# A graph attention layer on one core: the four PSUM copies of ScalarE's step move ahead of its relus, its exponentials between them

## The chip, the core and the metric

One core of a Trainium2 chip runs the whole layer in one launch. The metric is the device time of that launch in microseconds. Of the core's engines, PE (TensorE) multiplies and transposes, DVE (VectorE) does statistics, masks and the softmax's pieces, ACT (ScalarE) does relus, exponentials and copies out of PSUM, POOL (GpSimd) issues gathers, and SP issues plain DMAs. Each engine runs its own instructions strictly in the order of the program; semaphores make one engine wait for another.

## The reference

```python
h0 = relu(layernorm(x))                       # x: 50000 x 128, 50000 edges sorted by destination
h = (h0 @ W_node.T).reshape(N, 4, 32)
e = (edge_attr @ W_edge.T).reshape(E, 4, 32)  # edge_attr: 50000 x 64
att = sum(concat([h[src], h[dst], e], -1) * a, -1)
att = where(att > 0, att, 0.2 * att)
m = maximum(segment_max(att, dst), 0)
ex = exp(att - m[dst])
denom = segment_sum(ex, dst) + (E - deg)[:, None] * exp(-m)
out = x + segment_sum((ex / denom[dst])[:, :, None] * h[src], dst)
```

## The kernel before

The sorted edges are cut into 32 chains, each walked in windows of at most 128 edges, 14 windows a chain. A **round** takes one window of all 32 chains, and a **step** takes 4 of these windows: 8 steps a round, 112 steps in all (`STEPS`). Step t is numbered within its round as g = t mod 8. Every engine has a loop over steps, unrolled, whose step t works on several steps of the data at once, at fixed distances. Written as name(step of the data), the order on each engine in its step t is this:

- **POOL**: gather(t), four indirect DMAs that fetch 128 source rows each into `xs` (L757). xs has five slots (`XS`), so gather(t) waits until the source relus of step t-5 are done. At g = 2 two more indirect DMAs fetch the windows of a coming round (L744, L747).
- **DVE**: statistics(t) of the source and node rows (L978, L984), a row mask (L991), means(t), which writes `negmean` (L998); then outputs(t-19), which adds the sums in PSUM to x (L1004) and waits for PE's sums(t-19); then a mask (L1012) and the weighted rows `v` of t-17 (L1018). Between these stand the small pieces of the round before: at g = 2 `tgt` (L1049), which waits for PE's products of the round's last step, at g = 4 `z_a` (L1074), which waits for PE's 96 small matmuls, at g = 5 `mfwd` (L1093), which waits for a PE transpose, at g = 7 `sfwd` (L1111), which waits for the exponential `ex` of ACT.
- **ACT**: the source relus rs(t) and the node relus rn(t), four instructions each, which need means(t); at g = 6 the exponentials `em` and `ex` of the round before; then four copies out of PSUM: `hs`(t-3), `efT`(t-1), `rsT`(t-1), `rnT`(t-1).
- **PE**: at g = 3 the 96 small matmuls (L1394); products(t-2) (L1350, L1354); sums(t-18) (L1321), which need `v`; h(t-2) (L1331), which needs the copies hs(t-3), efT(t-1) and rsT(t-2), since the first two free the banks of `p_h`; the edge transposes(t) into `p_h` (L1338); the transposes of the source rows(t) (L1361), which need rs(t), and of the node rows(t) (L1366), which need rn(t). `p_src` and `p_node` have one buffer each.

After step 111 the loops go on for 20 steps that only drain: outputs, masks, weighted rows and sums. The functions of ACT follow; `within(t)` says that step t exists, and `wait` is a wait that is left out where its value isn't positive.

Of the kernel before, what the change touches and what calls it, by code (L numbers as in the profile page):

```python
# [330 lines left out]
def gat_layer(nc, x, src, dst, edge, w_node, w_edge, att, out):  # L331
# [18 lines left out]
    GB = C // GU  # L350
    ROUNDS = 14
# [32 lines left out]
    with ctx:  # L384
# [187 lines left out]
        def within(s):  # L572
            return 0 <= s < STEPS

        def wait(engine, semaphore, value):
            if value > 0:
                engine.wait_ge(semaphore, value)
# [646 lines left out]
        @windows_path.scalar  # L1224
        def _(act):
            with nc.allow_non_contiguous_dma("the attention's vectors, once"):
                act.dma_start(pad_scratch[0:E].rearrange("(p e) -> p e", p=16), dst.rearrange("(p e) -> p e", p=16)).then_inc(pad_stored, 16)
                act.wait_ge(pad_set, 1)
                act.dma_start(pad_scratch[E:E + 16].unsqueeze(0), pad[:, :]).then_inc(pad_stored, 16)
                act.dma_start(w_node_sb[:, :], w_node).then_inc(w_loaded, 16)  # L1230
                for i in range(2):
                    act.dma_start(w_edge_sb[:, i, :], w_edge).then_inc(w_loaded, 16)
                for h in range(H):
                    act.dma_start(att_col[h * HD:(h + 1) * HD, :], att[h].rearrange("(k j) -> j k", k=3)).then_inc(w_loaded, 16)

            def relu_rows(s):
                act.wait_ge(means_ready, s + 1)
                wait(act, src_T, s - SH + 1)
                for i in range(GU):
                    last = nc.scalar.activation(rs[:, s % SH, i, :], xs[:, s % XS, i, :], ACT.Relu,  # L1240
                                                bias=negmean[:, s % SH, i // 2, 0, i % 2:i % 2 + 1])
                last.then_inc(src_relu, 1)
                wait(act, node_T, s - SH + 1)
                for i in range(GU):
                    last = nc.scalar.activation(rn[:, s % SH, i, :], xn[:, s % XN, i, :], ACT.Relu,  # L1245
                                                bias=negmean[:, s % SH, i // 2, 1, i % 2:i % 2 + 1])
                last.then_inc(node_relu, 1)

            def exponentials(c):
                act.wait_ge(mseg_ready, c + 1)  # L1250
                wait(act, wrow_ready, c)
                nc.scalar.activation(em[:, :], mseg[:, :], ACT.Exp, scale=-1.0).then_inc(em_ready, 1)
                act.wait_ge(diff_ready, c + 1)
                nc.scalar.activation(ex[:, :], diff[:, :], ACT.Exp).then_inc(ex_ready, 1)

            def step(t):
                if within(t):
                    relu_rows(t)
                if t % GB == 6 and 0 <= t // GB - 1 < ROUNDS:
                    exponentials(t // GB - 1)  # L1260
                s = t - HELD
                if within(s):
                    act.wait_ge(h_done, s + 1)
                    act.wait_ge(edge_T, min(s + 3, STEPS))
                    wait(act, v_ready, s - HR + 1)
                    nc.scalar.copy(hs[:, s % HR, :, :].rearrange("p (q u) c -> p q u c", q=2), ph).then_inc(h_sb, 1)  # L1266
                s = t - 1
                if within(s):
                    act.wait_ge(edge_T, s + 1)
                    wait(act, edge_done, s - SH + 1)  # L1270
                    nc.scalar.copy(efT[:, s % SH, :, :], pe_T).then_inc(edge_T_sb, 1)  # L1271
                    act.wait_ge(src_T, s + 1)
                    wait(act, h_done, s - SH + 1)
                    nc.scalar.copy(rsT[:, s % SH, :, :], p_src[:, :, :]).then_inc(src_T_sb, 1)  # L1274
                    act.wait_ge(node_T, s + 1)
                    wait(act, tgt_done, s - SH + 1)
                    nc.scalar.copy(rnT[:, s % SH, :, :], p_node[:, :, :]).then_inc(node_T_sb, 1)  # L1277

            for t in range(STEPS + 2 * GB):
                step(t)  # L1280
# [158 lines left out]
```

## Time and profile before

| what | value |
| --- | --- |
| median of 3 runs | 713.88 us (710.99 to 720.77) |
| the profiled execution | 717.61 us, of which the instructions span 715.9 us |
| busy PE, DVE, ACT, POOL | 610.9, 542.2, 475.6, 457.7 us |
| mean granted TensorE clock | 0.900 |

The profiled execution is one run, 3.7 us above the median. Busy time is a sum over the whole span; the start, the long middle in which all engines work, and the drain at the end have different limits. The granted clock is a share of 2.4 GHz: 0.50 is the lower level, 1.2 GHz.

### The profile page before, as it was taken

What the parts mean: (1) busy time and instruction counts of PE and PEld (TensorE: products, weight loads), DVE (VectorE), ACT (ScalarE), POOL (GpSimd) and SP (SyncE); (2) the same over time, 40 slices, a digit from 0 to 9 for tenths busy, and PEclk for the clock granted to TensorE, in tenths of its full rate; (3) what the DMA queues carried; (4) which work ended last, traced back from release to release, by engine and by line L of the source; (5) the groups of instructions that cost most, each with busy time, mean ns of one, the idle gap of its engine ahead of it and who ended that gap; (6) DMA issues with size and microseconds to landing.
All of it is one profiled execution on the core that took longest, in us unless ns stands there. A gap on an engine that the chain in (4) does not pass through costs nothing. (4 is left out here: it accounts for less than half of the span.)

```text
span 715.9 us, 19953 instructions
## 1 busy us (share of the span) xinstructions
PE 610.9 (85%) x5703; PEld 592.8 (83%) x5703; DVE 542.2 (76%) x1779; ACT 475.6 (66%) x1373; POOL 457.7 (64%) x488
## 2 busy tenths in 40 slices
PE   0148689899998998989989899998999989999964
PEld 0138589899998998989989899898998989999953
DVE  2334254658979789798897988979889797897997
ACT  0048476947877877777777777777787787796500
POOL 0477777776777776777767767777777777670000
PEclk9999857858999899998999989999899999998979
DMA  1377644756888778787777887878877788774233
GB/s 44 84 177 168 146 128 123 153 151 161 189 208 172 200 195 185 195 178 186 198 180 200 184 218 196 186 189 178 211 199 177 194 211 198 185 207 131 61 103 96
DMA packets 210240, 120.70 MB, mean 169 GB/s; under 512 B 79328, under 2 KB 195716, under 8 KB 210116
## 3 DMA queue, kind: packets, MB, share of 16 engines
q1 hardware_dynamic: 193986, 89.25, 47.6%
q0 software_dynamic: 15232, 29.85, 20.5%
q8 instruction: 46, 0.75, 0.4%
q14 instruction: 62, 0.51, 0.2%
q10 hardware_dynamic: 914, 0.33, 0.2%
HBM read 89.61 MB, written 29.95 MB: 167 GB/s over the span
## 5 line engine op out<-in xcount | busy, mean ns | idle before, releaser
L757 POOL DMA_INDIRECT xs<-in_x_dram,idx x448 | 431.3, 963 | 161.5 <-issue 153.5
L1240 ACT ACTIVATE rs<-xs,negmean 128x128 f32<-128x128 f32 x448 | 143.3, 392 | 178.4 <-DVE negmean L998 174.2
L1331 PE MATMUL p_h<-w_h,rsT 128*128 128x132 f32 x896 | 149.4, 319 | 40.1 <-ACT efT L1271 38.9
L1331 PEld LDWEIGHTS p_h<-w_h,rsT 128*128 128x128 f32 x896 | 132.7, 224 | 48.1 <-issue 48.1
L1245 ACT ACTIVATE rn<-xn,negmean 128x128 f32<-128x128 f32 x448 | 141.6, 388 | 0.0
L1321 PE MATMUL p_out<-v,mask 128*128 128x128 f32 x824 | 126.1, 300 | 3.6 <-DVE v L1018 3.6
L1354 PE MATMUL p_att<-w_tgt,rnT 128*128 128x4 f32 x896 | 124.0, 262 | 0.5 <-issue 0.5
L1354 PEld LDWEIGHTS p_att<-w_tgt,rnT 128*128 128x128 f32 x896 | 117.6, 204 | 0.5 <-issue 0.5
L1321 PEld LDWEIGHTS p_out<-v,mask 128*128 128x128 f32 x824 | 108.0, 204 | 4.7 <-issue 4.7
L978 DVE BATCH_NORM_STATS2 moments<-xs 128x6 f32<-128x256 f32 x224 | 92.1, 417 | 15.7 <-DMA xs<-in_x_dram,idx 15.5
L1004 DVE TENSOR_TENSOR o<-p_out,xn 128x512 f32<-128x512 f32 x103 | 70.2, 681 | 29.7 <-PE p_out L1321 29.0
L984 DVE BATCH_NORM_STATS2 moments<-xn 128x6 f32<-128x256 f32 x224 | 90.7, 416 | 0.0
L1361 PE MATMUL p_src<-ident,rs 128*128 128x128 f32 x448 | 79.3, 307 | 10.9 <-ACT rs L1240 10.9
L1266 ACT COPY hs<-p_h 128x528 f32<-128x528 f32 x112 | 65.2, 582 | 17.9 <-PE p_h L1331 14.2
L1012 DVE TENSOR_TENSOR mask<-p_z,rel_col 128x512 f32<-128x512 f32 x112 | 75.6, 675 | 0.0
L1366 PE MATMUL p_node<-ident,rn 128*128 128x128 f32 x448 | 75.3, 296 | 0.1
L1018 DVE TENSOR_TENSOR v<-hs,p_z 128x512 f32<-128x512 f32 x112 | 75.2, 672 | 0.2 <-issue 0.2
L1361 PEld LDWEIGHTS p_src<-ident,rs 128*128 128x128 f32 x448 | 63.4, 163 | 11.6 <-ACT rs L1240 11.3
L1277 ACT COPY rnT<-p_node 128x512 f32<-128x512 f32 x112 | 66.2, 591 | 0.8 <-PE p_node L1366 0.8
L1274 ACT COPY rsT<-p_src 128x512 f32<-128x512 f32 x112 | 65.6, 585 | 0.0
L1350 PEld LDWEIGHTS p_att<-w_edge,efT 128*128 128x128 f32 x448 | 63.6, 205 | 0.9
L1350 PE MATMUL p_att<-w_edge,efT 128*128 128x8 f32 x448 | 63.4, 250 | 0.0
(152 smaller groups left out, 614.2 us busy)
## 6 DMA issues: line engine op xcount, KB each, us to landing
xn<-in_x_dram SPq DMA_DIRECT2D x104, 256.0 KB
out_dram<-o SPq DMA_DIRECT2D x104, 256.0 KB
ef<-in_edge_attr_dram SPq DMA_DIRECT2D x448, 32.0 KB
rel_row<-relative_node_scratch SPq DMA_DIRECT2D x56, 256.0 KB, 4.8
xs<-in_x_dram,idx POOLq DMA_INDIRECT x448
xn<-in_x_dram SPq DMA_DIRECT2D x8, 176.0 KB
out_dram<-o SPq DMA_DIRECT2D x8, 176.0 KB
same_as_before_scratch<-same SPq DMA_DIRECT2D x14, 64.5 KB
```

The costliest lines, as they stand in the source:

```text
L757: gp.indirect_dma_start(out=xs[:, s % XS, i, :], out_offset=None, in_=x, in_offset=bass.IndirectOffsetOnAxis(ap=idx[:, r % 3, u:u + 1], ax ...
L978: nc.vector.bn_stats(moments[:, r % 2, q, 0, :, :].rearrange("p u m -> p (u m)"), xs[:, s % XS, i:i + 2, :].rearrange("p u d -> p d u")).t ...
L984: nc.vector.bn_stats(moments[:, r % 2, q, 1, :, :].rearrange("p u m -> p (u m)"), xn[:, s % XN, i:i + 2, :].rearrange("p u d -> p d u")).t ...
L1012: nc.vector.tensor_tensor(mask[:, s % SH, :, :], iota_ps.unsqueeze(1).broadcast_to([P, GU, P]), rel_col[:, r % 4, us].unsqueeze(2).broadca ...
L1240: last = nc.scalar.activation(rs[:, s % SH, i, :], xs[:, s % XS, i, :], ACT.Relu, bias=negmean[:, s % SH, i // 2, 0, i % 2:i % 2 + 1])
L1245: last = nc.scalar.activation(rn[:, s % SH, i, :], xn[:, s % XN, i, :], ACT.Relu, bias=negmean[:, s % SH, i // 2, 1, i % 2:i % 2 + 1])
L1321: last = nc.tensor.matmul(bank_of_sums(s)[:, i, :], mask[:, s % SH, i, :], v[:, s % SH, i, :], start=True, stop=True)
L1331: last = nc.tensor.matmul(ph[:, i // 2, i % 2, :], rsT[:, s % SH, i, :], w_h[:, :], start=True, stop=True)
L1350: last = nc.tensor.matmul(p_edge[:, r % 2, u:u + 2, :], efT[:, s % SH, q, :], w_edge2[:, :, :], start=True, stop=True)
L1354: last = nc.tensor.matmul(p_tgt[:, r % 2, u, :], rnT[:, s % SH, i, :], w_tgt[:, :], start=True, stop=True)
L1361: last = nc.tensor.transpose(p_src[:, i, :], rs[:, s % SH, i, :], ident[:, :])
L1366: last = nc.tensor.transpose(p_node[:, i, :], rn[:, s % SH, i, :], ident[:, :])
```

## The change

In each step ACT makes the four copies first, then the source relus, then at g = 6 the two exponentials, then the node relus. No instruction is added or removed, no wait of any instruction is changed, and no other engine's order changes.

```diff
-            def relu_rows(s):
+            def relu_sources(s):
                 act.wait_ge(means_ready, s + 1)
...
                 last.then_inc(src_relu, 1)
+
+            def relu_nodes(s):
                 wait(act, node_T, s - SH + 1)
...
             def step(t):
-                if within(t):
-                    relu_rows(t)
-                if t % GB == 6 and 0 <= t // GB - 1 < ROUNDS:
-                    exponentials(t // GB - 1)
                 s = t - HELD
                 if within(s):
                     act.wait_ge(h_done, s + 1)
...
                     nc.scalar.copy(rnT[:, s % SH, :, :], p_node[:, :, :]).then_inc(node_T_sb, 1)
+                if within(t):
+                    relu_sources(t)
+                if t % GB == 6 and 0 <= t // GB - 1 < ROUNDS:
+                    exponentials(t // GB - 1)
+                if within(t):
+                    relu_nodes(t)
```

On ACT, in one step of the middle, before (the semaphores that an instruction waits for stand in brackets: `means_ready` comes from DVE, `h_done`, `edge_T`, `src_T` and `node_T` from PE):

```order
L1240 ACTIVATE rs<-xs,negmean 128x128 [waits src_T,means_ready]
L1240 ACTIVATE rs<-xs,negmean 128x128 x3
L1245 ACTIVATE rn<-xn,negmean 128x128 [waits node_T]
L1245 ACTIVATE rn<-xn,negmean 128x128 x3
L1266 COPY hs<-p_h 128x528 [waits edge_T,h_done]
L1271 COPY efT<-p_h 128x256 [waits edge_done,edge_T]
L1274 COPY rsT<-p_src 128x512 [waits h_done,src_T]
L1277 COPY rnT<-p_node 128x512 [waits tgt_done,node_T]
```

The same step on ACT now:

```order
L1264 COPY hs<-p_h 128x528 [waits edge_T,h_done]
L1269 COPY efT<-p_h 128x256 [waits edge_done,edge_T]
L1272 COPY rsT<-p_src 128x512 [waits h_done,src_T]
L1275 COPY rnT<-p_node 128x512 [waits tgt_done,node_T]
L1240 ACTIVATE rs<-xs,negmean 128x128 [waits src_T,means_ready]
L1240 ACTIVATE rs<-xs,negmean 128x128 x3
L1247 ACTIVATE rn<-xn,negmean 128x128 [waits node_T]
L1247 ACTIVATE rn<-xn,negmean 128x128 x3
```

The copies no longer stand behind a wait for DVE; the relus now stand behind the waits of the copies for PE, the last of them for the node transposes of step t-1.

On ACT at g = 6, before, with the exponentials behind all eight relus:

```order
L1240 ACTIVATE rs<-xs,negmean 128x128 [waits src_T,means_ready]
L1240 ACTIVATE rs<-xs,negmean 128x128 x3
L1245 ACTIVATE rn<-xn,negmean 128x128 [waits node_T]
L1245 ACTIVATE rn<-xn,negmean 128x128 x3
L1252 ACTIVATE em<-mseg 128x128 [waits mseg_ready]
L1254 ACTIVATE ex<-diff 128x128 [waits diff_ready]
L1266 COPY hs<-p_h 128x528 [waits edge_T,h_done]
```

The same place now:

```order
L1275 COPY rnT<-p_node 128x512 [waits tgt_done,node_T]
L1240 ACTIVATE rs<-xs,negmean 128x128 [waits src_T,means_ready]
L1240 ACTIVATE rs<-xs,negmean 128x128 x3
L1254 ACTIVATE em<-mseg 128x128 [waits mseg_ready]
L1256 ACTIVATE ex<-diff 128x128 [waits diff_ready]
L1247 ACTIVATE rn<-xn,negmean 128x128 [waits node_T]
L1247 ACTIVATE rn<-xn,negmean 128x128 x3
```

The exponentials moved ahead of the four node relus and behind the four copies.

## Rows read from the trace of the kernel before

**Rows 1.** Waits between 190 and 632 us: total us, times, longest.
```profile
ACT rs L1240 <- DVE negmean L998: 95.4, 71, 2.7
...
PE p_h L1331 <- ACT efT L1271: 27.6, 40, 1.3
DVE o L1004 <- PE p_out L1321: 21.3, 19, 2.1
DVE z_a L1074 <- issue: 14.2, 10, 1.6
DVE sfwd L1111 <- ACT ex L1254: 8.6, 10, 1.0
DVE tgt L1049 <- PE p_att L1354: 8.5, 7, 1.3
DVE mfwd L1093 <- PE p_att L1401: 8.1, 10, 0.8
```

**Rows 2.** Stretches: length, busy PE, PEld, DVE, ACT, POOL, then granted clock, DMA.
```profile
293.40:296.60 3.20, 3.20 (x17) 3.20 (x16) 2.90 (x11) 2.93 (x9) 2.06 (x3) 0.50 0.73 207
297.00:320.00 23.00, 20.61 (x180) 19.87 (x178) 19.52 (x61) 17.12 (x51) 16.88 (x18) 1.00 0.82 178
320.70:323.90 3.20, 3.20 (x17) 3.20 (x17) 3.20 (x13) 2.56 (x9) 2.34 (x3) 0.50 0.68 191
...
190.00:632.00 442.00, 412.68 (x4063) 402.36 (x4061) 377.57 (x1227) 338.44 (x980) 323.40 (x339) 0.93 0.79 193
```

**Rows 3.** POOL's timeline, one round: start, us, instruction, idle before it.
```profile
300.73 0.88 POOL L744 DMA_INDIRECT src_win<-in_src_dram,first_i  x1 [0.30 <-issue]
...
303.09 0.95 POOL L757 DMA_INDIRECT xs<-in_x_dram,idx  x1 [0.30 <-issue]
...
345.20 0.88 POOL L744 DMA_INDIRECT src_win<-in_src_dram,first_i  x1 [0.30 <-issue]
```

**Rows 4.** ACT's timeline, step 46, at g = 6.
```profile
305.33 1.28 ACT L1240 ACTIVATE rs<-xs,negmean 128x128 f32<-128x128 f32 x4 [2.72 <-DVE negmean L998]
306.51 1.27 ACT L1245 ACTIVATE rn<-xn,negmean 128x128 f32<-128x128 f32 x4
...
307.88 0.29 ACT L1254 ACTIVATE ex<-diff 128x128 f32<-128x128 f32 x1
308.08 0.58 ACT L1266 COPY hs<-p_h 128x528 f32<-128x528 f32 x1
308.56 0.36 ACT L1271 COPY efT<-p_h 128x256 f32<-128x256 f32 x1
...
309.30 0.59 ACT L1277 COPY rnT<-p_node 128x512 f32<-128x512 f32 x1
```

**Rows 5.** PE's timeline, steps 43 to 46.
```profile
288.76 2.56 PE L1394 MATMUL p_att<-tgt,maskT 128*128 128x4 bf16 x96
...
300.51 0.60 PE L1361 MATMUL p_src<-ident,rs 128*128 128x128 f32 x4
...
304.85 0.60 PE L1361 MATMUL p_src<-ident,rs 128*128 128x128 f32 x4
305.28 0.60 PE L1366 MATMUL p_node<-ident,rn 128*128 128x128 f32 x4
...
306.98 1.14 PE L1321 MATMUL p_out<-v,mask 128*128 128x128 f32 x8
309.07 1.14 PE L1331 MATMUL p_h<-w_h,rsT 128*128 128x132 f32 x8 [0.95 <-ACT efT L1271]
```

**Rows 6.** PE's timeline in the early steps 8 and 14.
```profile
93.19 2.10 PE L1331 MATMUL p_h<-w_h,rsT 128*128 128x132 f32 x8 [2.79 <-ACT efT L1271]
...
129.31 1.93 PE L1331 MATMUL p_h<-w_h,rsT 128*128 128x132 f32 x8 [2.17 <-ACT efT L1271]
```

**Rows 7.** The timelines of POOL and DVE: the last gather, the last means.
```profile
643.90 0.95 POOL L757 DMA_INDIRECT xs<-in_x_dram,idx  x1 [0.31 <-issue]
...
664.72 0.17 DVE L998 TENSOR_SCALAR negmean<-moments 128x8 f32<-128x8 f32 x1
```

## The prediction

> **What bounds the kernel now.** I read first the waits of the long middle [rows 1], then the busy time by stretches [rows 2], then the timelines of POOL, ACT and PE within one round [rows 3 to 5]. Two neighbouring window fetches of POOL stand 345.20 - 300.73 = 44.47 us apart [rows 3]: that is a round of 8 steps, and the 442 us from 190 to 632 hold 442 / 44.47 = 9.94 of them.
>
> DVE's round is fully told by its rows: 377.57 us busy [rows 2] is 38.0 a round, and the five waits of rows 1 (21.3 + 14.2 + 8.6 + 8.5 + 8.1 = 60.7 us) are 6.1 a round. Together 44.1 of 44.47; 0.4 is unexplained. Four of the five waits (52.1 us) are for PE, one (8.6 us) for ACT's `ex`. PE is busy 412.68 / 9.94 = 41.5 us a round [rows 2] and waits 27.6 / 9.94 = 2.8 us for `efT` [rows 1]. So PE waits for ACT, ACT waits for DVE's means (95.4 us), and DVE waits for PE: a ring, in which none of the three is full.
>
> POOL is nearly full, though its busy time (323.40 of 442 us) hides it. A gather takes 0.95 us and 0.30 us pass before the next one, in which it waits for nothing that the profile shows [rows 3]. A round needs 32 x 1.25 + 2 x (0.88 + 0.30) = 40.0 + 2.4 = 42.4 us. Only 44.47 - 42.4 = 2.1 us a round are free.
>
> The clock: twice a round PE runs about 3.2 us at the lower level, 0.50, once some 4.5 us after the start of the 96 small matmuls at 288.76 and once at 320.70; between them it has 1.00 [rows 2, 5]. Each stretch costs about half its length, 1.6 us of PE.
>
> **The copies ahead of the relus.** Before, the ring goes through ACT's eight relus. In step 46 rs starts at 305.33, as soon as the means are there (ACT had waited 2.72 us), and rn, `em`, `ex` and `hs` follow; `efT` ends at 308.92, and PE's h starts at 309.07 after 0.95 us of waiting [rows 4, 5]. So h came 3.7 us after the means. Neither `hs` nor `efT` needs the means. Now both can run as soon as PE has made their inputs in its step before. PE's step 46 would go from its sums, 306.98 + 1.14 = 308.1, into h, 0.95 us earlier. I therefore cost the 40 waits of PE at zero afterwards: 2.8 us a round won on PE. What hides the copies is PE's own work: between the node transposes of one step and the source transposes of the next lie products, sums, h and edge transposes, and a whole step is 304.85 - 300.51 = 4.34 us [rows 5].
>
> What the change adds is a new dependence: the relus stand behind `rnT`, which waits for PE's node transposes of the step before. Those start at 305.28 and end at 305.88 in step 45 [rows 5]; with 0.59 for `rnT` [rows 4] rs(46) can start at about 306.5, not at 305.33: 1.2 us later. Behind it are queued em, ex and rn on ACT, and for rs wait PE's source transposes and POOL's gather five steps on. PE would reach its source transposes at 304.85 + 4.34 = 309.2; rs, which takes 1.28, is done at 307.8, so 1.4 us of cover remain. rn, with the two exponentials ahead of it (0.4 us from the end of rn to the end of ex) and 1.27 of its own, ends at 309.5 against 305.28 + 4.34 = 309.6: just covered at g = 6, by 0.6 us in other steps. Where PE runs at the lower clock its part grows and ACT's doesn't, so the cover grows too. For POOL the later relu costs nothing as long as gathers have a lead: the last one starts at 643.90 and its step's means come at 664.72 [rows 7], and POOL works on later steps than DVE throughout.
>
> **The exponentials.** `ex` ended at 308.17 [rows 4], 2.84 us after rs began. Now it ends 1.28 + 0.4 = 1.7 us after rs begins, but rs may begin 1.2 us or more later. The wait of sfwd, 0.86 us each, could vanish if rs is on time and grow to about 1.5 if the small matmuls at g = 3 have made PE late. I take 1.2.
>
> **DVE's other waits.** z_a (14.2 / 10 = 1.4 each) and tgt (8.5 / 7 = 1.2 each) are for PE work at the beginning of PE's step; PE's two to three waits in the steps ahead of them, 27.6 / 40 = 0.7 each, are gone by then, so I take both at zero. Of the o waits (2.1 a round) I leave half, 1.1, behind the 2.56 us of small matmuls and their low clock, which stay. mfwd (0.8) stands right behind such an o and stays. Sum left: 1.2 + 1.1 + 0.8 = 3.1 of 6.1 us.
>
> **The sum.** DVE's round becomes 38.0 + 0.4 + 3.1 = 41.5 us, PE's without waits 41.5, POOL's is 42.4. The bound passes to POOL. Three chains so close do not fit without loss, so I take 42.6: 1.9 us a round won. From 190 to 664.72 us [rows 7] there are 474.7 / 44.47 = 10.7 rounds: 20 us. Ahead of 190 us PE waits for `efT` 2.79 us at 93.19 and 2.17 us at 129.31 [rows 6], in a stretch where PE then runs on without a gap; I count both, 5 us. The start up to step 8 and the drain have no copies that stand behind relus for long: nothing. Together 25 us. The profiled execution would go from 717.61 to 693 us, the median from 713.88 to 689; I say **690 us**.
>
> Bounds: at best POOL never waits (2.1 x 10.7 = 22 us), one low-clock stretch in the early part goes with the wait at 129.31 (1.6 us), and the early part gives 6: 30 us, 684. At worst nothing of DVE's waits goes: 714.
>
> A rule against the place of this bound. Rows 2 and 3 say that POOL is full with 73% busy time, because of the 0.30 us behind each gather. The Trainium skill (Perfetto Trace Analysis, section Identifying the Most-Contended Engine) judges Vector, Scalar and GPSIMD by occupancy and TensorE by the busy share of its weight loads, and calls the highest the most contended. By that it is PE (402.36 of 442, 91%), POOL comes third, and the floor of 42.4 isn't one; the sum would then end at 41.5.
>
> **The rivals.**
>
> First, POOL is no floor: the 0.30 us are not a cost of the queue but shrink when ACT frees xs slots in time. For it: nothing names a releaser of that gap. Against it: it is 0.30 in front of window fetches too, which don't wait for xs [rows 3]. The round would be 41.5, 3.0 us won: 3.0 x 10.7 + 5 = 37 us, 677 us. Chance 0.05. By the skill's rule above this is the case to expect; the rows bear it out little.
>
> Second, the wait only changes its place. ACT's 95.4 us of waiting for means become waits for PE, rs starts late by more than 1.2 us after the small matmuls (PE's step 43 carries 2.56 us more and a low clock), `ex` comes later, and sfwd, mfwd and o keep 5 of the 6.1 us. Then the round is 43.5 and the gain 1.0 x 10.7 + 2 = 12 us: 702 us. For it: the relus now have PE ahead of them in every step, and DVE is ahead of PE in each of its four waits. Against it: the cover of 1.4 us for rs. Chance 0.24, with 698 to 716 us.
>
> Third, slower. The ring PE node transposes, `rnT`, rs, rn, PE node transposes is closed and has no slack at g = 6: 0.60 + 0.59 + 1.28 + 0.4 + 1.27 = 4.14 us against PE's 4.34. If each hand-over costs 0.1 to 0.2 us, PE stops shortly in front of rs or rn in every step, and these gaps bring further low-clock stretches. It decides from four of them a round on: PE's 41.5 then has 2 x 1.6 more and some 2 us of waits, 46.7, 2.2 more than now: 10.7 x 2.2 = 24 us slower, 738 us. For it: the low clock at 320.70 follows small interruptions. Against it: ACT needs less than PE's step in seven of eight steps, and PE's waits for `efT` go. Chance 0.08.
>
> That the change does not do what it says is excluded by the order on ACT, which shows the copies ahead in every step.
>
> **How the numbers follow.** Forecast 0.63 (684 to 697 us), POOL no floor 0.05, wait moves 0.24, slower 0.08. What a measurement of this kernel tells from no change is about 2%, 14 us: below 699.6 is faster, above 728.2 slower. Faster: 0.63 + 0.05 + a little of the second rival, 0.02 = 0.70; within 2%: 0.22; slower: 0.08. The range reaches from 680, between the best case and the first rival, to 706, in the middle of the second; outside are the slow case, the upper half of the second rival and the first.
>
> **What the changed profile would show.** Right: PE's wait for `efT` in front of h all but gone; ACT's wait for means smaller and new waits of `rnT` or `hs` for PE; z_a and tgt without waits; a round between POOL's window fetches of about 42.6 us, with POOL's gaps at 0.30 nearly everywhere. Wrong: PE waiting for rs or rn in front of its transposes in most steps; sfwd waiting 1.5 us or more; POOL waiting for rs; more than two low-clock stretches a round.

## The result, and the profile after

The changed kernel takes 707.68 us (median of 6 runs, 706.81 to 710.71), against 714.54 us for the kernel before on the same chip: a ratio of 0.9889, with a 95% interval of 0.9848 to 0.9929. So it is 7 us faster, or 1.1%, less than the 2% below which the prediction would call no change. The forecast was 690 us with a range of 680 to 706, and the time lies above it. The profiled execution took 706.91 us. Where runs of a kernel lie more than 1.5% above its fastest, its ratio is taken without them.

The page of the changed kernel: busy time of each engine, then three of its groups (busy time, mean ns, idle time just before them and its releaser).

```profile
PE 601.4 (85%) x5703; PEld 582.4 (83%) x5703; DVE 541.7 (77%) x1779; ACT 475.2 (67%) x1373; POOL 458.1 (65%) x488
...
PE 42%; SPq 14%; DVE 13%; issue 11%; DMA 11%; ACT 5%; POOL 3%; DVEq 0%; ACTq 0%; POOLq 0%
...
L1240 ACT ACTIVATE rs<-xs,negmean 128x128 f32<-128x128 f32 x448 | 145.2, 414 | 74.0 <-DVE negmean L998 73.9
...
L1335 PE MATMUL p_h<-w_h,rsT 128*128 128x132 f32 x896 | 141.5, 309 | 0.0
...
L1264 ACT COPY hs<-p_h 128x528 f32<-128x528 f32 x112 | 67.0, 598 | 109.0 <-PE p_h L1335 94.3
```

PE's h no longer waits for anything (0.0), and ACT's waiting has moved from the relus to `hs`. The second line is the chain that ended last: **14% of it is SPq**, SP's queue of DMA issues, which the prediction never costed.

The waits of the long middle, 190 to 632 us, which answer to [rows 1] (us in total, times, longest):

```profile
POOL xs L757 <- issue: 109.9, 321, 5.6
ACT hs L1264 <- PE p_h L1335: 79.2, 33, 7.4
DVE o L1004 <- PE p_out L1325: 23.1, 17, 2.4
...
ACT rs L1240 <- DVE negmean L998: 16.2, 11, 3.4
DVE o L1004 <- DMA out_dram<-o: 13.6, 9, 4.9
DVE sfwd L1111 <- ACT ex L1256: 11.6, 9, 1.3
DVE mfwd L1093 <- PE p_att L1405: 7.3, 9, 0.8
...
DVE z_a L1074 <- issue: 4.3, 5, 1.6
...
DVE tgt L1049 <- PE p_att L1358: 1.3, 2, 0.8
```

PE's 27.6 us of waiting for `efT` are gone, z_a is down from 14.2 to 4.3, and tgt from 8.5 to 1.3; sfwd is up from 8.6 to 11.6, and o waits for PE as before, 23.1 us against 21.3. One row is new: DVE waits **13.6 us for the store of an earlier o**, because o has four slots and the store of the slot's old content hasn't landed.

Where in the program the 7 us came from is read from one instruction per round, `ex`. The row gives its first and last start; nine rounds lie between.

Before:

```profile
L1254 ACT ACTIVATE ex<-diff x10: 292/293/299, 218.8 to 618.9; 128x128 f32<-128x128 f32 x10
```

After:

```profile
L1256 ACT ACTIVATE ex<-diff x10: 314/318/328, 209.2 to 611.5; 128x128 f32<-128x128 f32 x10
```

A round took (618.9 - 218.8) / 9 = 44.46 us before and (611.5 - 209.2) / 9 = 44.70 after. The middle gained nothing; it lost 2 us. Its granted clock fell too, from 0.93 to 0.90 in the 442 us; what that cost isn't separated from the rest. Of the 10.7 us between the two profiled executions, 9.6 lie ahead of the first of these rows and some 3 behind the last, where the next `ex` starts at 662.2 us before and at 651.9 after, a round of 43.3 against 40.4 us. The stretch from 95 to 190 us holds most of the early gain (busy time with instruction counts, then granted clock, DMA share, GB/s), first before, then after:

```profile
95.00:190.00 95.00, 91.24 (x752) 89.81 (x751) 60.67 (x220) 66.97 (x194) 69.92 (x74) 0.75 0.64 151
```

```profile
95.00:190.00 95.00, 86.14 (x800) 83.09 (x800) 67.73 (x246) 72.13 (x211) 72.12 (x76) 0.86 0.71 169
```

The wait of 2.79 us at 93.19 [rows 6] is gone, and PE does more instructions in the same time at 0.86 of full speed instead of 0.75. That the one caused the other isn't shown: with the order of the kernel before and a wait of 2.80 us at the same place, the stretch had a clock of 0.84 and 796 PE instructions in a run below (SP loaded further), and with the new order 0.78 and 774 in another (eight slots for o).

The middle isn't uniform. From step 24 to step 72 the changed kernel kept about 43.4 us a round; then a single round took 50.7 us, by the starts of `negmean` at 436.3 and 487.0. This is DVE there, and below it SP's queue (start, duration, line):

```profile
441.57 0.69 DVE L1004 TENSOR_TENSOR o<-p_out,xn 128x512 f32<-128x512 f32 x1
451.13 0.69 DVE L1004 TENSOR_TENSOR o<-p_out,xn 128x512 f32<-128x512 f32 x1 [4.94 <-DMA out_dram<-o]
```

```profile
444.30 0.41 SPq L709 DMA_DIRECT2D out_dram<-o  x1
445.29 0.39 SPq L609 DMA_DIRECT2D xn<-in_x_dram  x1
446.37 4.13 SPq L618 DMA_DIRECT2D ef<-in_edge_attr_dram  x4
450.56 0.72 SPq L635 DMA_DIRECT2D starts<-first_edge_scratch  x1
452.33 0.43 SPq L709 DMA_DIRECT2D out_dram<-o  x1
...
455.14 1.91 SPq L618 DMA_DIRECT2D ef<-in_edge_attr_dram  x4
457.10 0.42 SPq L640 DMA_DIRECT2D relative_node_scratch<-rel_bf  x1
```

DVE stands 4.94 us in front of o. SP issues one thing after the other: a load of nodes, four of edge features, a store, every other step a load of rows (L625), and once a round the small transfers of L631 to L648. Between them it loads the registers that hold the addresses, three loads a step of about 0.3 us each. Two stores are 8.0 us apart here, 452.33 - 444.30. Some 2.2 us of this lie in the four issues of edge features, which take 4.13 us at 446.37 and 1.91 at 455.14; what held them isn't shown. How full this queue is can be counted from its loads of `xn`, one a step. Before, then after (shortest, median and longest in ns, first and last start):

```profile
L609 SPq DMA_DIRECT2D xn<-in_x_dram x73: 383/393/890, 201.9 to 609.6; - x73
```

```profile
L609 SPq DMA_DIRECT2D xn<-in_x_dram x71: 383/393/901, 202.2 to 602.9; - x71
```

SP's waits in the changed kernel, 190 to 632 us, the longest two:

```profile
SPq L635 <- DMA first_edge_scratch<-first_i: 4.7, 5, 1.9
SPq L607 <- DVE o L1004: 1.9, 7, 0.4
```

The loads are 407.7 / 72 x 8 = 45.3 us a round before and 400.7 / 70 x 8 = 45.8 after, with hardly any wait. **SP was slower than the engines already before** (45.3 against 44.46) and lived on its lead: its last load of edge features for step 24 was issued 22.7 us ahead of PE's edge transposes, that for step 96 only 13.4 us. After the change the engines ran faster, and the lead fell from 27.1 us at step 24 to 7.2 at step 72.

### The profile page after: what moved, and what is told of

Same layout as the page of the kernel before. It is cut to its first block, busy times and chain, and to the rows that moved or that the text cites. A ratio compares the mean times of both kernels' runs of the same rounds, so it can differ in the third digit from the quotient of the medians.

```text
span 705.2 us, 19953 instructions
## 1 busy us (share of the span) xinstructions
PE 601.4 (85%) x5703; PEld 582.4 (83%) x5703; DVE 541.7 (77%) x1779; ACT 475.2 (67%) x1373; POOL 458.1 (65%) x488
## 2 busy tenths in 40 slices
DMA packets 210240, 120.70 MB, mean 171 GB/s; under 512 B 79328, under 2 KB 195716, under 8 KB 210116
## 3 DMA queue, kind: packets, MB, share of 16 engines
q0 software_dynamic: 15232, 29.85, 20.7%
## 4 chain that ended last, share of the span: by engine, by line
PE 42%; SPq 14%; DVE 13%; issue 11%; DMA 11%; ACT 5%; POOL 3%; DVEq 0%; ACTq 0%; POOLq 0%
PE p_out L1325 9%; PE p_h L1335 9%; PE p_att L1358 7%; SPq L618 5%; PE p_node L1370 4%; DMA first_edge_scratch<-first_i 4%; PE p_src L1365 4%; PE p_att L1398 3%; PE p_att L1354 3%; DMA dst_win<-padded_dst_scratch,first_i 3%; POOL xs L757 2%; DVE o L1004 2%; ACT rs L1240 2%; PE p_h L1342 2%; DMA hs<-in_dst_dram 2%
## 5 line engine op out<-in xcount | busy, mean ns | idle before, releaser
L1325 PE MATMUL p_out<-v,mask 128*128 128x128 f32 x824 | 134.9, 314 | 27.9 <-DVE o L1004 17.2
L1335 PE MATMUL p_h<-w_h,rsT 128*128 128x132 f32 x896 | 141.5, 309 | 0.0
L1325 PEld LDWEIGHTS p_out<-v,mask 128*128 128x128 f32 x824 | 115.5, 217 | 31.4 <-DVE o L1004 18.7
L1335 PEld LDWEIGHTS p_h<-w_h,rsT 128*128 128x128 f32 x896 | 130.4, 221 | 0.0
L1365 PE MATMUL p_src<-ident,rs 128*128 128x128 f32 x448 | 73.9, 292 | 12.9 <-ACT rs L1240 12.9
L1370 PE MATMUL p_node<-ident,rn 128*128 128x128 f32 x448 | 72.4, 287 | 4.6 <-ACT rn L1247 3.9
L1275 ACT COPY rnT<-p_node 128x512 f32<-128x512 f32 x112 | 68.9, 615 | 2.3 <-PE p_node L1370 1.9
L1365 PEld LDWEIGHTS p_src<-ident,rs 128*128 128x128 f32 x448 | 58.4, 153 | 14.0 <-ACT rs L1240 13.9
L1272 ACT COPY rsT<-p_src 128x512 f32<-128x512 f32 x112 | 67.7, 604 | 0.0
L1370 PEld LDWEIGHTS p_node<-ident,rn 128*128 128x128 f32 x448 | 55.0, 148 | 10.9 <-ACT rn L1247 10.5
```

What stands on the lines that cost most here:

```text
L1325: last = nc.tensor.matmul(bank_of_sums(s)[:, i, :], mask[:, s % SH, i, :], v[:, s % SH, i, :], start=True, stop=True)
L1335: last = nc.tensor.matmul(ph[:, i // 2, i % 2, :], rsT[:, s % SH, i, :], w_h[:, :], start=True, stop=True)
L1365: last = nc.tensor.transpose(p_src[:, i, :], rs[:, s % SH, i, :], ident[:, :])
L1370: last = nc.tensor.transpose(p_node[:, i, :], rn[:, s % SH, i, :], ident[:, :])
```

## The experiments

**SP relieved, after and before.** The row loads and the once-a-round transfers go from SP's queue to ACT's, behind the node relus; everything else stays.

```diff
 SP:
-                    if s % 2 == 0 and s > 2:
-                        load_rows(s)
...
-                if g == 7 and b + 2 < LAST:
-                    store_starts(b + 2)
...
 ACT:
             for t in range(STEPS + 2 * GB):
                 step(t)
+                transfers(t)
```

> The changed kernel, with the row loads and the per-round chores of SP (starts, windows, flags) issued by ACT's queue behind its node relus instead. Theory S (SP's queue of DMA issues needs about 46 us a round, more than the others, and eats its lead of 27 us by step 72): SP's round falls to about 41 us, no wait of the outputs for their stores is left, all rounds take about 43 us, 698 us. Rival R1 (the stores were late because the DMA engines are full): the same bytes move, about 707 us and the same wait. Rival R2 (the 51 us round of the changed kernel is a chance event): 707 us within 1%, and no such wait, as without the move. Rival R3 (the ring of DVE, ACT and PE sets the rounds): 707 to 712 us, ACT has more to do.

> The kernel before, with the same move of row loads and chores from SP to ACT. Theory S: before, SP still had 13 us of lead at the end, so relieving it gives little, 710 to 716 us, rounds 44 to 44.5 us set by the ring. If SP had bound the kernel before as well: 703 us or less. R1, R3: 714 us.

On the changed kernel: 691.68 us, ratio 0.9685 (0.9649 to 0.9721). On the kernel before: 715.94 us, ratio 0.9985 (0.9951 to 1.002). So SP's queue costs the changed kernel 16 us (15 by the ratios) and the kernel before nothing. In the first one SP waits again, and DVE's wait for stores is gone. SP's waits from 190 to 632 us, and its `xn` loads:

```profile
SPq L619 <- PE p_h L1381: 42.5, 23, 4.4
SPq L703 <- DVE o L998: 11.0, 6, 4.8
```

```profile
L610 SPq DMA_DIRECT2D xn<-in_x_dram x71: 383/384/807, 202.0 to 576.3; - x71
```

42.8 us a round (374.3 / 70 x 8), and now it is paced by PE. The bytes are the same (120.71 MB against 120.70) and the DMA engines' busy share in the middle is 0.79 in both, so it was not the transfers but their issue. The Trainium skill (Trainium Kernel Development and Optimization, section Key Constraints) says the same: issuing from several engines only saves the sequencer's issue time. The trace agrees; here that time was worth 16 us.

**SP loaded further.** One load of 4 bytes a step on SP's queue.

```diff
+                if within(t):
+                    sp.dma_start(extra[0:1, t:t + 1], x[t:t + 1, 0:1]).then_inc(extra_in, 16)
```

> The changed kernel, with one more load of 4 bytes a step on SP's queue, 112 in all, which nobody waits for until the end. Theory S: each costs SP about 0.4 us, 3.3 us a round, and once the lead is gone all of it shows: 45 us more, about 750 us. R1: a few hundred bytes more, 707 to 710 us. R2, R3: 707 to 712 us.

> The kernel before, with the same 112 small loads on SP's queue. Theory S: 46 us more of SP against a lead of 13 us at the end: about 33 us slower, 747 us, so close to the changed kernel with the same loads, since SP sets both. R1, R3: 714 to 717 us, and the changed kernel with the loads stays 7 us faster.

After: 741.74 us, ratio 1.0378 (1.0353 to 1.0404). Before: 749.67 us, ratio 1.0497 (1.0471 to 1.0522). Each extra issue (0.39 us and the gap behind it) stretches SP's round to 49.4 and 49.0 us, in this order:

```profile
L611 SPq DMA_DIRECT2D xn<-in_x_dram x70: 388/402/635, 202.4 to 628.9; - x70
```

```profile
L611 SPq DMA_DIRECT2D xn<-in_x_dram x70: 388/402/415, 206.1 to 629.1; - x70
```

The 112 loads move 448 bytes in all, yet the kernel before becomes 35 us slower, as theory S expected (747 us); the changed kernel ends 8 us below what the theory gave it. Where the 8 us between the two medians lie isn't shown: the profiled execution of the kernel before took 742.30 us, the shortest of its five, and that of the changed kernel 742.09.

**Eight slots for o.** `OR` is 8 instead of 4.

> The whole change with the issues on SP as in the changed kernel, but eight buffers for o instead of four, so that DVE needn't wait for a store that SP issues late (13.6 us between 180 and 620 us). Theory 1, the late stores are where SP's queue reaches DVE: the wait goes, 694 to 698, and SP's loads keep just enough of their lead. Theory 2, SP's rate is a bound everywhere: the late queue then shows at the loads of xn, edge features or rows, and the time stays at 702 to 708. If the queue were not the cause at all: 707.

701.40 us, ratio 0.9807 (0.9754 to 0.9861): between the two theories. The wait for stores is gone, and this took its place:

```profile
DVE moments L984 <- DMA xn<-in_x_dram: 39.8, 29, 2.4
```

The queue that was late with stores is now late with loads, so theory 2 has the mechanism; the time is a little below the 702 to 708 us that I gave it.

**The parts of the change, with SP relieved.** First the copies alone (exponentials behind both relus), and again on another chip together with the whole change:

```diff
                 if within(t):
                     relu_sources(t)
+                if within(t):
+                    relu_nodes(t)
                 if t % GB == 6 and 0 <= t // GB - 1 < ROUNDS:
                     exponentials(t // GB - 1)
-                if within(t):
-                    relu_nodes(t)
```

> Only the first part of the change: the four copies go first, both relus follow, and the exponentials stay behind the node relus; row loads and the chores of a round are issued by ACT, as in the run that gave 691.7 us with the whole change and 715.9 us with none of it. Theory 1, the copies carry the gain (PE's wait for efT, 2.8 us a round, goes with them; the exponentials come 1.6 us a round later than between the relus): 691.7 + about 10 x 0.5 to 1.6 = 695 to 707, taken 697. Theory 2, both parts are needed: 708 to 716.

> The copies ahead of both relus and the exponentials behind them, transfers issued by ACT, once more: its runs lay at 698 and at 708 to 710. Theory 1, the stop at sfwd (2.5 us a round here) decides: 704 to 711, clearly above both kernels that have the exponentials earlier, though PE's wait for efT is gone. Theory 2, the copies carry the gain and the runs were disturbed: 692 to 700.

> The kernel of 691.7 us once more, unchanged, for comparison on the same chip with the order before this one and the one behind it: 689 to 695 by every theory.

Then the exponentials alone, between the relus, with the copies behind:

> Only the second part: source relus, exponentials, node relus and then the four copies; transfers issued by ACT as in the run of 715.9 us without any of the change. Theory 1, the copies carry the gain: PE goes on waiting for efT (2.8 us a round, a little more where the exponentials are) and DVE wins about half a us a round at sfwd, so 708 to 716, taken 712. Theory 2, the exponentials carry at least half of it: 704 or less.

Copies alone: median 708.78 us of 4 runs (697.83 to 710.22), then 709.77 us of 12 (697.71 to 711.91); the ratio of the second set is 0.9861 (0.9814 to 0.9908), a gain of about 10 us. The whole change again: 691.56 us (690.21 to 694.05). Exponentials alone: 694.70 us (692.00 to 697.25), ratio 0.9683 (0.9634 to 0.9733), where the whole change had 0.9685 and 0.9687. My theory that the copies carry the gain fell: **the exponentials alone bring as much as the whole change, within what these runs can tell.** The two traces of the copies alone are of runs of 708.87 and 709.76 us; what the shorter runs wait for isn't known. DVE's waits in the middle, copies alone (708.87 us):

```profile
DVE o L998 <- PE p_out L1364: 31.0, 19, 2.3
DVE sfwd L1105 <- ACT ex L1294: 24.5, 10, 2.8
...
DVE mfwd L1087 <- PE p_att L1444: 8.2, 10, 0.8
```

Exponentials alone, with PE's row of `efT`:

```profile
DVE o L998 <- PE p_out L1364: 29.6, 21, 2.3
PE p_h L1374 <- ACT efT L1313: 20.7, 33, 1.2
DVE z_a L1068 <- issue: 16.1, 11, 1.7
DVE mfwd L1087 <- PE p_att L1444: 8.1, 10, 0.8
```

In the second kernel PE still waits 20.7 us for `efT`, and it costs nothing that shows in the ratios. In the first no `efT` wait is left, but the copies stand ahead of the exponentials too, so `ex` comes later: sfwd waits 24.5 us where it waited 8.6 [rows 1], and this eats what z_a and tgt win in that run. The rounds follow DVE's waits: 63.7 us of them in the 442 us with the copies alone, in rounds of 44.40 us by the `ex` row, which is 6.4 a round; 53.8 us with the exponentials alone, in rounds of 43.16, which is 5.3 a round. The `ex` rows, in that order:

```profile
L1294 ACT ACTIVATE ex<-diff x10: 307/308/313, 211.0 to 610.6; 128x128 f32<-128x128 f32 x10
```

```profile
L1294 ACT ACTIVATE ex<-diff x10: 292/293/298, 212.3 to 600.7; 128x128 f32<-128x128 f32 x10
```

**The exponentials alone, SP as before.**

> The exponentials between the relus alone, copies behind, and every issue on SP as in the kernel before. Theory S, SP's queue takes about 46 us a round whatever the order: the gain of 21 us that this order has with the transfers on ACT shrinks as that of the whole change did (24 to 7), so 703 to 711. Rival, only the copies' order runs into the queue: 693 to 699.

710.81 us, ratio 0.9941 (0.9902 to 0.9980). 21 us with SP relieved (715.94 against 694.70) shrink to about 5: this order meets the same queue, and DVE waits for stores again.

```profile
DVE o L1004 <- DMA out_dram<-o: 27.6, 20, 4.7
```

**Exponentials ahead of both relus**, SP relieved:

```diff
-                if within(t):
-                    relu_sources(t)
                 if t % GB == 6 and 0 <= t // GB - 1 < ROUNDS:
                     exponentials(t // GB - 1)
+                if within(t):
+                    relu_sources(t)
```

> The kernel of 691.7 us (whole change, transfers issued by ACT) with the exponentials one place further ahead: four copies, exponentials, source relus, node relus. In the trace of that kernel diff lies ready 3.9 us before ACT begins the exponentials and DVE then waits 1.3 us a round at sfwd; here they begin 1.2 us earlier and the source relus of one step in eight 0.4 us later. Theory 1, DVE's stop at sfwd is what the order of ACT sets the round by (without any of the change 0.9 us a round and 715.9 us, with the exponentials alone none and 694.7): the stop goes, 11 x 0.4 to 1.3 us, 678 to 687. Theory 2, the stop is only where DVE's slack shows and the wait moves on to o: 689 to 694.

689.79 us (684.67 to 692.48), ratio 0.9641 (0.9581 to 0.9701), beside 691.56 on the same chip: not to be told apart. By its median it is the fastest kernel here that leaves nothing out. The wait for `ex` is gone, from 12.0 to 1.5 us, and a wait for POOL's window of targets came:

```profile
DVE rel L776 <- DMA dst_win<-padded_dst_scratch,first_i: 12.1, 2, 6.9
```

**Fewer gathers.** From step 8 on, two of POOL's 32 gathers a round are left out, and the rows of an earlier step are used in their place, so the results are wrong and only the time counts. The same edit on the whole change and on this last order, both with SP relieved:

```diff
+        def skipped(s):
+            return 1 if s >= GB and s % 4 == 3 else 0
...
-                for i, u in enumerate(range(us.start, us.stop)):
+                for i, u in enumerate(range(us.start, us.stop - skipped(s))):
```

> The kernel of 691.7 us with one gather of sixteen left out from step 8 on (the last unit of every fourth step keeps the rows of an earlier step in its place): 2 of 32 gathers a round, 2 x 1.26 = 2.5 us of POOL's round. Theory P, as predicted, POOL's gathers set the round of 43 us: the round falls to what is next, about 41.5 us, and the time by 12 x 1.5 = 18 us, to 672 to 680. Theory Q, POOL is full but nothing waits for it (DVE finds its rows there): 688 to 693.

> The kernel with the exponentials ahead of both relus (689.8 us, transfers issued by ACT) with one gather of sixteen left out from step 8 on, as in the run of 689.9 us (the last unit of every fourth step keeps the rows of an earlier step). There DVE's rounds took 41.5 us until, every third or fourth round, it waited 5 to 7 us for the window of targets that POOL gathers between the rows; POOL's own round stayed at 42.9. Theory P, POOL is the bound once SP's issues and DVE's stop at sfwd are both out of the way: those waits go and the round is 41.5 us, so 689.8 - 11 x 1.3 = 675, range 671 to 680. Theory Q, PE and DVE set 42.9 us by themselves there too and POOL only happens to agree: 686 to 690.

On the whole change: 689.87 us, ratio 0.9639 (0.9584 to 0.9695), 1.8 us below the kernel with all gathers: theory Q. On the last order: 666.10 us, ratio 0.9307 (0.9245 to 0.9370), 24 us below, more than theory P asked for (671 to 680 us). The middle of the two with fewer gathers, in the same order:

```profile
190.00:632.00 442.00, 425.05 (x4214) 417.23 (x4211) 389.10 (x1257) 350.62 (x1014) 308.34 (x321) 0.92 0.77 195
```

```profile
190.00:632.00 442.00, 433.06 (x4413) 425.03 (x4412) 405.19 (x1297) 358.92 (x1036) 304.56 (x320) 0.94 0.77 197
```

The round is then 40.92 us, by ten rounds of `ex`:

```profile
L1297 ACT ACTIVATE ex<-diff x11: 329/329/331, 201.2 to 610.4; 128x128 f32<-128x128 f32 x11
```

With all gathers it is 42.49 in the same order ((593.8 - 211.4) / 9). So POOL is a bound in the last order, where the engines alone need less than 41 us, and not in the order of the change, where PE and DVE take 42.9 us by themselves (first `ex` 207.6, last 593.3). Of the 24 us, 10 lie ahead of the first `ex` (201.2 against 211.4 us); only the rest, some 14 us, is what theory P counted, and what the early part gained from isn't shown. These kernels also move fewer bytes, which these runs don't separate from POOL's time.

## Why the prediction was wrong, point by point

- **PE's wait for `efT` goes**: right, 27.6 us to none. **Worth 2.8 us a round**: wrong. The exponentials alone leave 20.7 us of that wait standing and have the whole change's ratio. It was slack of PE, which waits there or elsewhere.
- **rs starts 1.2 us later, and this is covered**: right. Behind the end of `negmean` rs starts 1.3 us later in the median of steps 24 to 103, against 0.03 before. In the middle PE's transposes wait for rs not at all, and for rn 2.6 us in total, 10 times. The slower rival, the closed ring, did not come.
- **The exponentials; sfwd at 1.2 us**: the size was right (11.6 / 9 = 1.3), the weight was not. I gave this part a small loss, and with SP relieved it is the part that carries the gain; with the copies put ahead alone, `ex` came late enough for 2.5 us of waiting a round in the traced run.
- **z_a and tgt without waits, mfwd unchanged**: nearly. z_a keeps 4.3 us of 14.2, tgt 1.3 of 8.5, mfwd is 0.8 each.
- **Half of the o waits go, 1.1 us a round left**: wrong. They stay at 23.1 us, 2.3 a round, and with SP relieved at 22.9. This is most of why DVE's round isn't the 41.5 us of the sum.
- **The early part gives 5 us**: mis-sized; the first `ex` comes 9.6 us earlier, and that this is the gone wait's doing isn't shown. **The drain gives nothing**: right; from the last means to the end it is 51.2 us before and 50.7 after, and the 3 us behind the last `ex` row fall into the round ahead of it.
- **"The bound passes to POOL", 42.6 us a round: this is the step that failed.** The sum compared DVE, PE and POOL and left out SP's queue, 45.3 us a round already before. From step 24 to 72 the round was 43.4 us on SP's lead; then the stores came late and DVE gave it back, so that the whole middle took 44.70 us a round. POOL, which the forecast put at the bound, was full from 27.7 to 460.0 us (no gap above 0.32 us), in rounds of 43.0 us ((424.6 - 80.3) / 8 by its window fetches) and not 42.4, yet with the queue relieved it was not what this order waited for: two gathers fewer a round changed 1.8 us.
- **The forecast of 690 us** is what the change gives when SP is relieved (691.6), but that is luck in part: PE and DVE take 42.9 us there, not the 41.5 that I added up, and POOL's 43.1 ((553.4 - 209.0) / 8) only agrees.
- **The rivals.** The second, that the wait changes its place, had the kind of outcome that came and 702 us, but named ACT's relus, not SP's stores. The first, POOL no floor, expected the 0.30 us to shrink and a round of 41.5 us; the gap stayed at 0.30 and neither came. The Trainium skill (Perfetto Trace Analysis, section Identifying the Most-Contended Engine) calls the engine with the highest share the most contended, PE by its weight loads. The trace of the changed kernel differs: PE has 407.42 of 442 us of them, and what the runs showed to bind is SP's queue. With SP relieved it goes both ways: POOL doesn't bind the order of the change, but with the exponentials ahead of both relus POOL, 75% busy (329.43 of 442 us), was the bound, and only behind it PE, with 425.03 of 442 us of weight loads.

What stays open: why the copies alone end at 44.4 us a round so evenly in both traced runs and yet reach down to 698 us in others, what sets the clock of the early part, and whether the last 24 us are POOL's issue time alone.

## What to carry to other kernels

Before a sum ends at the next engine, count a round of every queue that issues DMAs, in starts per step and not in busy time: a queue that is slower than the engines shows no wait on it as long as its lead lasts, and a change that makes the engines faster shortens the lead. A wait's length is not its price: of two waits of one ring, the one of the engine whose busy time and waits add up to the round (DVE here) is the one to take away. Try the parts of a change apart on a kernel whose next bound is out of the way; with it in place, the exponentials alone gave about 5 us of their 21.

## What the runs showed of the hardware

A plain DMA issue holds SP's queue for about as long whatever it moves: 0.39 us in the median for 256 KB of nodes, 0.33 for 32 KB of edge features, 0.38 for 4 bytes. 112 loads of 4 bytes, one a step, cost the kernel before 35 us. A gap of 0.30 us that no wait explains stood between POOL's gathers in the traces here, so POOL was full at about 75% of busy time (331.07 of 442 us with SP relieved, no gap above 0.3).
